# Layer norm, logits and choice of experts of the second layer by token halves; eight list rounds unrolled

## The diff under test

The layer norm's second step, the transposes, the copies to SBUF, the logits and the choice are each done for tiles 0 to 3 and for tiles 4 to 7 apart. On TensorE the transposes and logits of the first half stand ahead of the wait for the last Wo sum. On VectorE the scaling of the first half stands ahead of the last Wo sum's addition, and both halves of the choice follow the last copy of the transposed tokens. The transposed halves lie in other banks, and the logits of the halves in banks 0 and 1. The first eight rounds of the lists no longer stand in the loop: they follow the countdown product directly, in front of the reads of the plan into registers, and write their eight values straight into the lists, without the copy. The plan has two values instead of three, and the loop runs for the remaining pairs, at least one. In the case of more than 128 tokens for an expert, the lists are begun again.

```diff
--- before.py
+++ after.py
@@ -42,6 +42,7 @@
 SHC = [(c, min(P, SH - c)) for c in range(0, SH, P)]
 CAP = P
 ROUNDS = CAP // 8
+FIRST_PAIRS = 4
 RING = 4
 GRING = 2 * RING
 AHEAD = 4
@@ -188,8 +189,8 @@
         pair_at = sb("pair_at", [1, ROUNDS // 2])
         pair_on = sb("pair_on", [1, ROUNDS // 2])
         fits = sb("fits", [1, 1])
-        plan_f = sb("plan_f", [1, 3])
-        plan = sb("plan", [1, 3], I32)
+        plan_f = sb("plan_f", [1, 2])
+        plan = sb("plan", [1, 2], I32)
         sg, su = (a[:, :, :, :].rearrange("p u c s -> p u (c s)") for a in (Sm, Pr))
         hsh = sb("hsh", [P, len(SHC), 512])
         SHR = sb("SHR", [P, NT, D])
@@ -727,9 +728,11 @@
                 out_evac(B * HEADS - 2 + hh, B - 1, hh)
 
 
-            xt_evac(3, 0)
-            xt_evac(3, 1)
-            act.wait_ge(s_ld1, 1)
+            for half in range(2):
+                act.wait_ge(s_lt, 6 + half + 1)
+                act.activation(XT[:, 0, half * 512:half * 512 + 512], bank[4 + 2 * half][:, :], ACT.Copy)\
+                    .then_inc(s_xtA, 1)
+            act.wait_ge(s_ld1, 2)
             act.activation(rel1[:, :, :].rearrange("p j e -> p (j e)"), rel1[:, :, :].rearrange("p j e -> p (j e)"), ACT.Exp)\
                 .then_inc(s_eg1, 1)
             def shared_half(half):
@@ -1006,37 +1009,43 @@
             own.n = start + 16 * (KVH - 2)
             group(KVH - 1, own, last=True)
             ln_variance(0)
-            for hh in range(2):
-                out_rest(B * HEADS - 2 + hh, B - 1, hh)
-                x3_stats(B * KVH - 2 + hh, B - 2 + hh)
+            out_rest(B * HEADS - 2, B - 1, 0)
+            x3_stats(B * KVH - 2, B - 2)
+            out_rest(B * HEADS - 1, B - 1, 1)
+            ln_scale(3, 0)
+            x3_stats(B * KVH - 1, B - 1)
             ln_variance(1)
-            ln_scale(3, 0)
+
+            def xt_evac1(half):
+                dve.wait_ge(s_lt, 6 + half + 1)
+                dve.tensor_copy(XT[:, 1, half * 512:half * 512 + 512], bank[5 + 2 * half][:, :]).then_inc(s_xtV, 1)
+
+            def choose(half):
+                tiles = slice(4 * half, 4 * half + 4)
+                dve.wait_ge(s_lg1, half + 1)
+                own.link(dve.tensor_copy(Lg[:, tiles, :].rearrange("p j e -> p (j e)"), bank[half][:, 0:4 * E1]))
+                for j in range(4 * half, 4 * half + 4):
+                    own.mark(dve.max(top1[:, j, :], Lg[:, j, :]))
+                own.sync()
+                for j in range(4 * half, 4 * half + 4):
+                    own.mark(dve.max_index(topi1[:, j, :], top1[:, j, :], Lg[:, j, :]))
+                dve.tensor_tensor(rel1[:, tiles, :], top1[:, tiles, :], top1[:, tiles, 0:1].broadcast_to([P, 4, 8]),
+                                  ALU.subtract).then_inc(s_ld1, 1)
+                own.sync()
+                own.link(dve.tensor_copy(topf1[:, tiles, :], topi1[:, tiles, :]))
+                sixth, sixth_at = (a[:, tiles, K1 - 1:K1].broadcast_to([P, 4, E1]) for a in (top1, topf1))
+                experts1 = iota64[:, :].unsqueeze(1).broadcast_to([P, 4, E1])
+                own.mark(dve.tensor_tensor(Eg[:, tiles, :], experts1, sixth_at, ALU.is_le))
+                own.link(dve.tensor_tensor(eq1[:, tiles, :], Lg[:, tiles, :], sixth, ALU.is_equal))
+                own.mark(dve.tensor_tensor(eq1[:, tiles, :], Eg[:, tiles, :], eq1[:, tiles, :], ALU.mult))
+                own.link(dve.tensor_tensor(Lg[:, tiles, :], Lg[:, tiles, :], sixth, ALU.is_gt))
+                dve.tensor_tensor(chosen[:, :, half, :], eq1[:, tiles, :], Lg[:, tiles, :], ALU.add).then_inc(s_chosen, 1)
+
+            xt_evac1(0)
             ln_scale(3, 1)
-
-
-            xt_evac(3, 0)
-            xt_evac(3, 1)
-            dve.wait_ge(s_lg1, 1)
-            own.link(dve.tensor_copy(Lg[:, :, :].rearrange("p j e -> p (j e)"), bank[0][:, :]))
-            for j in range(NT):
-                own.mark(dve.max(top1[:, j, :], Lg[:, j, :]))
-            own.sync()
-            for j in range(NT):
-                own.mark(dve.max_index(topi1[:, j, :], top1[:, j, :], Lg[:, j, :]))
-            dve.tensor_tensor(rel1[:, :, :], top1[:, :, :], top1[:, :, 0:1].broadcast_to([P, NT, 8]), ALU.subtract)\
-                .then_inc(s_ld1, 1)
-            own.sync()
-
-            own.link(dve.tensor_copy(topf1, topi1[:, :, :]))
-            sixth, sixth_at = (a[:, :, K1 - 1:K1].broadcast_to([P, NT, E1]) for a in (top1, topf1))
-            experts1 = iota64[:, :].unsqueeze(1).broadcast_to([P, NT, E1])
-            by_half = lambda a: a[:, :, :].rearrange("p (h q) e -> p h q e", h=2)
-            own.mark(dve.tensor_tensor(Eg[:, :, :], experts1, sixth_at, ALU.is_le))
-            own.link(dve.tensor_tensor(eq1[:, :, :], Lg[:, :, :], sixth, ALU.is_equal))
-            own.mark(dve.tensor_tensor(eq1[:, :, :], Eg[:, :, :], eq1[:, :, :], ALU.mult))
-            own.link(dve.tensor_tensor(Lg[:, :, :], Lg[:, :, :], sixth, ALU.is_gt))
-            chosen_tiles = chosen[:, :, :, :].rearrange("p q h e -> p h q e")
-            dve.tensor_tensor(chosen_tiles, by_half(eq1), by_half(Lg), ALU.add).then_inc(s_chosen, 1)
+            xt_evac1(1)
+            choose(0)
+            choose(1)
             dve.wait_ge(s_eg1, 1)
             own.link(dve.tensor_reduce(csum[:, :], rel1[:, :, 0:K1], AX, ALU.add))
             own.link(dve.reciprocal(crs[:, :], csum[:, :]))
@@ -1049,19 +1058,24 @@
             own.link(dve.tensor_tensor(count[:, :], count2[:, 0:E1], count2[:, E1:2 * E1], ALU.add))
             own.mark(dve.tensor_scalar(pair_on[:, :], pair_at[:, :], most2[0:1, 0:1], None, ALU.is_lt))
             own.link(dve.tensor_reduce(most[:, :], count[:, :], AX, ALU.max))
-            own.mark(dve.tensor_reduce(plan_f[:, 1:2], pair_on[:, :], AX, ALU.add))
-            own.mark(dve.tensor_scalar(layer_on[:, :], layer_at[:, :], most[0:1, 0:1], None, ALU.is_lt))
-            own.link(dve.tensor_scalar(fits[:, :], most[:, :], float(CAP), None, ALU.is_le))
-            own.mark(dve.tensor_reduce(plan_f[:, 0:1], layer_on[:, :], AX, ALU.add))
-            own.link(dve.tensor_scalar(plan_f[:, 2:3], fits[:, :], -1.0, 1.0, ALU.mult, ALU.add))
+            own.mark(dve.tensor_reduce(fits[:, :], pair_on[:, FIRST_PAIRS:], AX, ALU.add))
+            own.link(dve.tensor_scalar(layer_on[:, :], layer_at[:, :], most[0:1, 0:1], None, ALU.is_lt))
+            own.mark(dve.tensor_scalar(plan_f[:, 1:2], fits[:, :], 1.0, None, ALU.max))
+            own.link(dve.tensor_reduce(plan_f[:, 0:1], layer_on[:, :], AX, ALU.add))
             dve.tensor_copy(plan[:, :], plan_f[:, :]).then_inc(s_lay, 1)
 
             dve.wait_ge(s_mT, 1)
             own.link(dve.tensor_tensor(V2[:, :], bank[2][:, :], countdown[:, :], ALU.mult))
+            for r in range(2 * FIRST_PAIRS):
+                eight = lists[:, 8 * r:8 * r + 8]
+                own.link(dve.max(eight, V2[:, :]))
+                own.mark(dve.match_replace(V2[:, :], eight, V2[:, :], 0.0))
+                if r + 1 < 2 * FIRST_PAIRS:
+                    own.sync()
             dve.wait_ge(s_lay, 1)
             layers = dve.value_load(plan[0:1, 0:1], min_val=1, max_val=NT)
-            short_pairs = dve.value_load(plan[0:1, 1:2], min_val=1, max_val=ROUNDS // 2)
-            long_way = dve.value_load(plan[0:1, 2:3], min_val=0, max_val=1)
+            more_pairs = dve.value_load(plan[0:1, 1:2], min_val=1, max_val=ROUNDS // 2 - FIRST_PAIRS)
+            own.sync()
 
 
             def tile_indices(k, u):
@@ -1098,20 +1112,21 @@
             short = Tally(dve, s_short)
             start = own.n
             unrolled = 4
-            with dve.If(long_way < 1):
-                with dve.Fori(0, short_pairs) as r:
+            with dve.If(layers < 2):
+                with dve.Fori(0, more_pairs) as r:
                     short.n = 6 * r
                     for i in range(2):
                         passed(dve)
-                        round_of_eight(V2[:, :], P, ds(16 * r + 8 * i, 8), short)
-            with dve.If(long_way > 0):
-                own.mark(dve.tensor_copy(V[:, 0:T // 2], V2[0:E1, :]))
+                        round_of_eight(V2[:, :], P, ds(16 * FIRST_PAIRS + 16 * r + 8 * i, 8), short)
+            with dve.If(layers > 1):
+                own.mark(dve.tensor_tensor(V[:, 0:T // 2], bank[2][0:E1, :], countdown[0:E1, :], ALU.mult))
+                own.mark(dve.tensor_scalar(lists[E1:P, :], lists[E1:P, :], 0.0, None, ALU.mult))
                 own.link(dve.scalar_tensor_tensor(V[:, T // 2:T], countdown[0:E1, :], -float(T // 2), bank[3][0:E1, :],
                                                   ALU.add, ALU.mult))
             with dve.Fori(0, layers) as l:
-                with dve.If(long_way > 0):
+                with dve.If(layers > 1):
                     with dve.Fori(0, ROUNDS // unrolled) as r:
-                        inner.n = start + 2 + l * 3 * ROUNDS + r * 3 * unrolled
+                        inner.n = start + 3 + l * 3 * ROUNDS + r * 3 * unrolled
```

(37 more changed lines are left out.)

## The program it belongs to

```python
x = x + tanh(g_xattn[1]) * L1_xattn(layernorm(x), ctx)      # Wo projection summed over the heads
x = x + tanh(g_ffn[1]) * L1_ffn(layernorm(x))

def L1_ffn(x):                                  # x: 1024 x 256
    router_logits = x @ gate_w.T                # 1024 x 64 experts
    topk_w, topk_idx = top_k(softmax(router_logits), 6)
    topk_w = topk_w / sum(topk_w)
    combine = sum(one_hot(topk_idx, 64) * topk_w)
    h = silu(einsum('th,eih->tei', x, experts_w1))      # 64 experts, 176 wide
    y = einsum('tei,ehi->teh', h, experts_w2)
    g, u = split(x @ shared_gate_up.T)                  # the shared expert, 352 wide
    return einsum('teh,te->th', y, combine) + (silu(g) * u) @ shared_down.T
```

## The kernel as it stood

| | |
|---|---|
| time, median of 3 | 682.67 us (681.25 to 688.0) |
| profiled execution | 681.18 us, span 679.3 us |
| PE busy | 560.7 us, 83% |
| DVE busy | 409.5 us, 60% |
| ACT busy | 281.2 us, 41% |
| POOL busy | 288.9 us, 43% |
| DMA | 63.38 MB, mean 93 GB/s |
| mean granted TensorE clock | 0.927 |

### Profiler output for the unedited kernel

The page is one execution under the profiler, slowest core; times in us unless marked ns, Lnnn a source line. Parts: engine busy times, 40 slices in busy tenths (PEclk is TensorE's granted clock), DMA queues, the critical chain, the costliest instruction groups (busy, mean ns, idle before and its releaser), DMA issues.

```text
span 679.3 us, 13339 instructions
## 1 busy us (share of the span) xinstructions
PE 560.7 (83%) x3667; PEld 489.6 (72%) x3667; DVE 409.5 (60%) x1444; ACT 281.2 (41%) x741; POOL 288.9 (43%) x351
## 2 busy tenths in 40 slices
PE   5767999946999999999999987817788888887880
PEld 2555888836999999999999975516677666766640
DVE  4647545565787888878887776762244444443446
ACT  3314353315666676676666641102122222222120
POOL 6023555422424244343434220204667777777520
PEclk9867999977999999999999997866789999999985
DMA  8000672000101001010100001303667777776476
GB/s 289 35 1 20 158 141 88 0 0 0 40 2 41 22 17 39 0 39 0 39 0 0 2 0 63 89 0 91 186 192 232 219 234 223 235 228 206 128 226 209
DMA packets 48700, 63.38 MB, mean 93 GB/s; under 512 B 8202, under 2 KB 35917, under 8 KB 48672
## 3 DMA queue, kind: packets, MB, share of 16 engines
q1 hardware_dynamic: 42400, 47.68, 23.8%
q0 software_dynamic: 6272, 15.35, 7.1%
HBM read 54.24 MB, written 10.85 MB: 96 GB/s over the span
## 4 chain that ended last, share of the span: by engine, by line
PE 56%; DVE 14%; DMA 12%; issue 11%; POOL 3%; ACT 1%; SPq 1%; DVEq 1%; POOLq 0%; ACTq 0%
PE bank L1243 14%; PE bank L1245 12%; PE bank L1244 12%; DMA Sb<-rows_d,idx_now 5%; DMA G<-rows_d,idx_now 5%; PE bank L1479 4%; PE bank L1340 4%; PE bank L1316 2%; PE bank L1470 2%; PE bank L1461 2%; DMA work<-y_d 2%; DVE work L1160 2%; PE bank L1422 1%; DVE yw L1090 1%; POOL y_d L548 1%
## 5 line engine op out<-in xcount | busy, mean ns | idle before, releaser
L499 POOL TENSOR_SCALAR Pr<-Pr,rs,flag 128x256 f32<-128x256 f32 x128 | 69.8, 555 | 122.1 <-DVE rs L951 122.1
L1090 DVE TENSOR_SCALAR yw<-bank,gate_of 128x256 f32<-128x256 f32 x64 | 30.9, 484 | 93.2 <-PE bank L1479 93.2
L548 POOL DMA_INDIRECT y_d<-yw,dest x64 | 65.3, 1020 | 36.8 <-issue 17.2
L1470 PEld LDWEIGHTS bank<-gT,w_sb 128*88 128x88 f32 x512 | 65.7, 165 | 7.9 <-ACT gT L755 1.7
L1479 PE MATMUL bank<-w_sb,hT 88*128 88x256 f32 x256 | 70.7, 401 | 0.8 <-DVE yw L1090 0.8
L1470 PE MATMUL bank<-gT,w_sb 128*88 128x128 f32 x512 | 70.4, 283 | 0.9 <-ACT gT L755 0.9
L687 ACT ACTIVATE Pr<-Sm,nmx 128x256 f32<-128x256 f32 x128 | 64.3, 506 | 10.7 <-DVE nmx L946 7.5
L759 ACT ACTIVATE hT<-bank 88x256 f32<-88x256 f32 x64 | 24.3, 379 | 94.4 <-PE bank L1470 87.6
L579 ACT ACTIVATE PrTh<-bank 128x512 fp32r<-128x512 f32 x64 | 39.2, 613 | 39.6 <-PE bank L1340 39.6
L943 DVE CUSTOM_DVE_ANT_0 Sm<-bank,maskb 128x256 f32<-128x256 f32 x128 | 49.2, 422 | 9.5 <-PE bank L1245 8.0
L1479 PEld LDWEIGHTS bank<-w_sb,hT 88*128 88x128 f32 x256 | 46.2, 201 | 5.5 <-issue 1.2
(11 more groups left out here) (223 smaller groups left out, 1690.0 us busy)
## 6 DMA issues: line engine op xcount, KB each, us to landing
w_sb<-in_w SPq DMA_DIRECT2D x64, 176.0 KB
w_sb<-in_w SPq DMA_DIRECT2D x64, 160.0 KB
work<-y_d SPq DMA_DIRECT2D x24, 256.0 KB, 4.5
Sb<-score_d SPq DMA_DIRECT2D x8, 512.0 KB, 10.6
wqkv_sb<-in_wqkv SPq DMA_DIRECT2D x8, 384.0 KB, 3.0
w_sb<-in_w SPq DMA_DIRECT2D x9, 256.0 KB, 7.6
wo_sb<-in_wo SPq DMA_DIRECT2D x8, 256.0 KB, 3.1
w_sb<-in_w SPq DMA_DIRECT2D x9, 128.0 KB, 6.6
```

The costliest lines, as they stand in the source:

```text
L499: pool.tensor_scalar(Pr[:, p, c, :], Pr[:, p, c, :], rs1[:, p, c:c + 1], flag[:, b:b + 1], ALU.mult, ALU.mult).then_inc(s_P, 1)
L548: pool.indirect_dma_start(y_d, bass.IndirectOffsetOnAxis(ap=dest[u % RING][:, 0:1], axis=0), yw[u % RING][:, :], None, bounds_check=K1 * T ...
L1470: last = mm(bank[2 + u % 2][0:IH, i * CAP:(i + 1) * CAP], w1_sb[:, u % RING, c, i * IH:(i + 1) * IH], gT[:, u % 2, c * CAP:(c + 1) * CAP], ...
```

## Timing with the edit

Run time went down by 0.91%.

Over 20 executions each, the changed kernel takes 672.53 us (median, 668.67 to 683.17) and the kernel before 678.11 us (673.73 to 694.37). The ratio is 0.9909, with a 95% interval of 0.9885 to 0.9934: about 6.2 us less, 4.5 to 7.8 us by the interval. The three executions known before the prediction had a median of 682.67 us, 4.6 us above that of the twenty. The changed kernel's profiled execution took 675.12 us.

What follows compares the result with a forecast made beforehand. The prediction took the serial chain from logits to gathers, between attention and experts, as the bound. Halves 2.3 us plus lists 3.0 us made 5.3 us, passed on whole, for 677.0 us, range 673.0 to 681.0.

Steps and rivals of the forecast that it cites:

- Halves of layer norm, logits and choice: Between attention and experts: with half the logits and choice done earlier, the count of tokens starts 2.3 us sooner.
- the end of the logits: On TensorE, with 16 matmuls ahead under the last layer norm, the second 16 end at about 416.5, 2.8 us earlier.
- the count would wait for those matmuls and not for the choice: On TensorE 16 shared-expert matmuls, 8.60 us, stand ahead of the count; the choice ends earlier, at about 422.6.
- early bound for the count: Earliest start forecast for the count: 424.5, in a span up to 426.4, instead of 427.90.
- Lists: List rounds before the expert loop: unrolling eight rounds, moving the pause and a smaller plan together save 3 us.
- the saving of a round: Unrolled list rounds lose the copy (about 0.1 us) and the loop's 0.3 us a pair: eight take about 13.9, against 15.9.
- The pause term: The 2.48 us of register reads and branches before the first round moves behind the eighth, partly hidden: about 1 us gained.
- within 1%: Whole kernel: the changed time lies within 1% of the time before; chance 0.69.
- The way to the other side: Half a logits burst loses the clock, slowing shared-expert matmuls and first experts, and the whole pause returns: 684 us.

## Review

### Why the prediction was right and wrong

**The main cause.** The gain of 0.9% (6.2 us, 4.5 to 7.8) comes from the rounds that make the experts' token lists: eight of them are unrolled, without the copy into the list, and the plan that steers the rest is read behind them and is smaller. With the unrolled rounds and the smaller plan alone the ratio was 0.9893 (0.9841 to 0.9945); with the halves of layer norm, logits and choice alone it was 0.999 (0.9961 to 1.0019). In the two profiles the stretch from the countdown product, which the rounds work on, to the first matmul that merges the lists fell from 23.58 to 18.74 us, 4.8 us less, while everything from the addition of the last Wo sum to the tokens X up to the count of each expert's tokens fell by 0.4 us. The first expert's gather begins 4.2 us behind the merge in both, so up to there the chain passes on 5.3 us. Behind it the times of single executions vary by more than that.

**The change forecast, 5.3 us, was near, but as the sum of two terms that both missed in the pair of profiles.**

- *Halves of layer norm, logits and choice: 2.3 us forecast, 0.4 found.* The step that failed is the end of the logits: of their 32 matmuls the second 16 "should start at about 413.6 and end at about 416.5", that is 6.1 and 9.0 us after the start of the last addition to X, and they ran from 7.9 to 11.5 us after it. The forecast took the logits' place from the order of the instructions and their clock from before. In the changed kernel the clock fell 4.3 us after that addition instead of 8.2, so the transposes of the second half took 1.72 us, their logits 3.65 us, and the shared expert's 16 matmuls 8.48 us, against 8.60 before. That the count would wait for those matmuls and not for the choice was said rightly: the choice ended 4.0 us ahead of the count. (The forecast's early bound for the count, 424.5 us, does not come out of its own terms: 416.5 and 8.6 are 425.1.)

  The cause is shown by filling TensorE's pauses with matmuls of zeros: the clock stayed at 1.00, the same work took 11.3 instead of 16.2 us, and the count came 2.7 us sooner after the last addition to X.

  The 0.4 us is luck of two executions. In three more kernels with the halves the distance from the last addition to X to the count was 20.0 us each time, with the clock falling 4.9 to 5.1 us after that addition; without the halves it was 20.4 us where the clock fell late (8.2 us) and 22.8 where it fell early (4.2 us). So the halves are worth 0.4 to 2.8 us by the traces; what they are worth when the clock falls late in both kernels no run shows. The times do not decide it. The halves alone gave 0.999 (0.9961 to 1.0019), but in that kernel the same looped list rounds and what follows them took 24.41 us instead of 23.58, and 0.8 us of a gain would be hidden by that.
- *Lists: 3.0 us forecast, 4.8 found.* The mis-sized step is the saving of a round: "8 rounds in about 13.9 us, against 15.9". The rounds took 1.52 us each (12.1 us for eight), not 1.74, against 15.7 before. I had given the loop only its turn, 0.3 us a pair, and the copy 0.1. In the loop, two of a round's three instructions also began only 0.14 and 0.15 us after the one before had ended, with queue work between; unrolled it was 0.02 us. With the copy put back into the unrolled rounds one took 1.59 us: 0.07 us for the copy, 0.37 us for the loop and its waits and columns that are computed from registers. The pause term had the right size, by a split that was not foreseen: 2.48 us idle ahead of the first round became 1.50 us behind the eighth, 1 us gained. With the reads ahead of the unrolled rounds the stretch was 0.4 us longer, so of that 1 us the hiding under the last strike-out gave 0.4. The rest is the size of the third read, which the plan no longer has (0.6 us by the trace of before); the forecast gave the smaller plan 0.1 us. A further 0.3 us came from the last pair and the step to the merge. The loop itself is no fixed price: its eight rounds took 15.68 us before and 16.77 us in the kernel with the halves alone, so against that kernel, which shares the halves, the lists gained 5.7 us.

The Trainium skill, "Advanced Engine Details and Errata", section Control Flow Timing, puts a compare-and-branch at about 108 ns and an unconditional branch at about 51 ns. The trace times no branch by itself, but has room for both: at the loop's turn 0.42 us pass between two instructions, within a pass 0.15 us, and the branches lie in the 0.27 us more.

**The time itself, 677.0 us with a range of 673.0 to 681.0, was too high: 672.53 us.** The step that failed is the level it started from: it took 682.67 us, the median of three executions, for the time of the kernel before, and over twenty that takes 678.11 us, 4.6 us less. (Its sum, 5.3 us, leads to 677.4 us; the 677.0 that it states is 0.4 us lower, without a reason given.) With the level of the twenty the same 5.3 us give 672.8 us. That this meets the measured time is partly luck, as the two terms missed in opposite directions. Executions of the kernel before ranged from 673.7 to 694.4 us, and a range built on three of them should have reached further down. That the gain would be within 1% was the likeliest case in the forecast, and it was so.

**The way to the other side.** The forecast had named it: half a burst of logits does not hold the clock, the low stretch falls on the shared expert's matmuls and the first experts, and the whole pause of the register reads returns. It came in part. The low clock fell on the transposes and logits of the second half and on the first 3.0 us of the shared expert, and took nearly all of the halves' 2.3 us. But the shared expert took no longer than before (8.48 us, 8.60 before), the first experts ran at no lower clock (0.80 over the first 40 us from the first gather, 0.69 before), the pause returned as 1.50 us of 2.48, and the list rounds, which are VectorE's alone, lost nothing.

A kernel with the count put ahead of the shared expert's matmuls shows how little room the halves have: in it the count began 0.14 us after the choice, the first list round started 3.5 us sooner, and then the merge waited for TensorE, which ended its put-back work 2.8 us after VectorE's last round, and came 0.8 us later than in the changed kernel (ratio to the kernel before 0.9915).

### What to carry to other kernels

A short loop on VectorE with waits computed from registers pays at every hand-over, not only at its turn: compare the idle time between its instructions with that between unrolled ones before you cost the unrolling. Registers read from memory stall the engine that reads them: here one read fewer was worth about 0.6 us, and a better place for the two others 0.4. A TensorE burst behind a lull can run at either level of the clock: cost it at both, and see whether another engine's work stands behind the same queue before you count an earlier result as a gain.

### What the runs showed of the hardware that was not expected

- *Waits computed from registers.* On VectorE the idle time between dependent instructions was 0.14 to 0.15 us in the loop and 0.02 us unrolled. The loop's waits and its list columns both use registers; the two were not separated. The same loop in another program had pauses of up to 0.22 us within a round and 0.57 us at its turn; why is open.
- *Reads into registers.* The chain of waits of the kernel before shows them one by one:

```profile
432.26 0.56 DVEq L1062
...
432.86 0.22 DVEq L1062
...
433.19 0.30 DVEq L1063
...
433.53 0.19 DVEq L1063
```

  The first costs about 0.9 us (432.26 to 433.15), each further one about 0.6 us.
- *When the clock falls varies.* With the same code in this stretch, the granted clock fell to 0.50 in one execution 8.2 us after the start of the last addition to X and in another 4.2 us after it, and the count moved by 2.5 us with it. The Trainium skill, "TensorE: Matmul & The Clock Gate", Part 1, says that the number of matmuls which one kernel runs at the low level at its start differs from run to run; the two traces show the like for a fall in the middle of a kernel. A single profile cannot settle the worth of a TensorE change of this size.
- *The expert loop varies more than either term.* From first gather to end it took 215.2 to 223.2 us in the eight profiled executions, with unchanged code; of the stretch from 456 to 500 us a part ran at clock 0.50 in all of them. Over the first 40 us from the first gather the mean granted clock was 0.69 in the kernel before, 0.78 with the halves alone, and 0.80 to 0.89 in the six kernels with unrolled rounds. Whether the shorter rounds bring that about, and a part of the gain with it, is not shown: from the first gather to the end it was 220.0 us in the profile before and 218.2 in that of the changed kernel.
